# Gathered halves added up in one block of 256 columns, edge counts from a column of ones

**Trace summary.** One profiled execution on the slowest core, in us unless ns is written; L12 is line 12 of the kernel. 1 busy time (PEld: TensorE's weight loads), 2 busy tenths in 40 slices (PEclk: granted clock), 3 DMA queues, 4 the chain that ended last, 5 costly groups with the idle time before them and its releaser, 6 DMA issues.

```text
span 3393.0 us, 53406 instructions
## 1 busy us (share of the span) xinstructions
PE 2227.5 (66%) x9589; PEld 1288.6 (38%) x9590; DVE 1136.1 (33%) x3223; ACT 556.2 (16%) x1269; POOL 1663.1 (49%) x1721
## 2 busy tenths in 40 slices
PE   3565666666677767686323445556667687796998
PEld 1333333434444445453000122223333343455887
DVE  5322222245444456455211112222223333335222
ACT  6222222311111111111000000001111111120110
POOL 2666555455444445453656554454544554421443
PEclk9877777778777788788555666667777888897999
DMA  5433223233222223232333323232333333322552
GB/s 166 137 98 97 85 86 87 77 88 90 82 84 83 76 86 92 77 92 73 87 93 95 99 87 91 87 99 84 104 96 104 100 108 117 108 93 91 166 167 92
DMA packets 154315, 332.55 MB, mean 98 GB/s; under 512 B 34181, under 2 KB 88423, under 8 KB 154245
## 3 DMA queue, kind: packets, MB, share of 16 engines
q0 software_dynamic: 85824, 248.21, 25.2%
q10 hardware_dynamic: 42630, 58.35, 4.9%
q1 hardware_dynamic: 25794, 25.32, 2.4%
HBM read 273.97 MB, written 58.72 MB: 98 GB/s over the span
## 4 chain that ended last, share of the span: by engine, by line
PE 41%; issue 27%; another core or an unknown queue 14%; DVE 6%; DVEq 4%; ACTq 3%; ACT 3%; DMA 2%; POOL 1%; SPq 1%; POOLq 0%
PE bank L389 14%; PE bank L1203 11%; PE bank L1397 6%; PE bank L1385 2%; PE bank L1338 2%; PE bank L1209 2%; PE bank L1304 1%; DVEq L639 1%; DVE S L639 1%; PE bank L1229 1%; DVEq L366 1%; PE bank L1225 1%; POOL G L505 1%; DVEq L82 1%
## 5 line engine op out<-in xcount | busy, mean ns | idle before, releaser
L505 POOL DMA_INDIRECT G<-xh_d,edges x782 | 772.2, 988 | 695.8 <-PE bank L1203 403.7
L505 POOL DMA_INDIRECT G<-hh_d,edges x782 | 755.2, 966 | 710.2 <-PE bank L1203 445.0
L1203 PE MATMUL bank<-G,S 128*128 x1960 | 675.2, 470 | 431.5 <-issue 282.2
L639 DVE SCALAR_TENSOR_TENSOR S<-edges,tv,iota 128x512 f16<-128x512 f16 x490 | 346.2, 749 | 579.9 <-issue 334.1
L1203 PEld LDWEIGHTS bank<-G,S 128*128 128x128 f16 x1960 | 220.2, 112 | 790.5 <-issue 681.3
L1201 PE MATMUL bank<-ones,S 128*128 128x1 f16 x980 | 176.6, 180 | 91.0 <-issue 46.8
L389 PE MATMUL bank<-fw,x1T 128*128 128x512 f32 x392 | 229.9, 715 | 0.0
L389 PE MATMUL bank<-w2r,hT 128*128 128x256 f32 x196 | 76.8, 530 | 109.8 <-ACT hT L1030 56.0
L813 DVE TENSOR_TENSOR res<-res,bank 128x256 f32 (+1 forms) x49 | 20.6, 421 | 375.4 <-remote 198.4
L1201 PEld LDWEIGHTS bank<-ones,S 128*128 128x128 f16 x980 | 99.2, 101 | 111.6 <-issue 66.1
L389 PE MATMUL bank<-x1T,big 128*128 128x128 f32 x392 | 71.2, 337 | 97.8 <-ACT x1T L1087 81.0
(11 more groups left out here) (216 smaller groups left out, 3109.3 us busy)
## 6 DMA issues: line engine op xcount, KB each, us to landing
hx_d<-mbuf ACTq DMA_DIRECT2D x49, 512.0 KB
G<-xh_d,edges POOLq DMA_INDIRECT x782
G<-hh_d,edges POOLq DMA_INDIRECT x782
big<-in_fwd_dram SPq DMA_DIRECT2D x8, 1024.0 KB
qT_d<-abuf ACTq DMA_DIRECT2D x49, 128.0 KB
hh_d<-HL ACTq DMA_DIRECT2D x49, 128.0 KB
mbuf<-qT_d ACTq DMA_DIRECT2D x49, 128.0 KB
hx_d<-res ACTq DMA_DIRECT2D x49, 128.0 KB
```

Source lines behind the costliest of these rows:

```text
L505: e.indirect_dma_start(G[:, r, n % SC, :], None, table, bass.IndirectOffsetOnAxis(ap=srcx[:, n:n + 1], axis=0)).then_inc(d_g[r], 16)
L639: VI.done(e.scalar_tensor_tensor(S[:, u, :, :], dst[:, bass.ds(c * SC, SC)].unsqueeze(2).to_broadcast([P, SC, P]), tv[:, bass.ds(k, 1)], i ...
L1203: ins = e.matmul(AGG[:], S[:, u, j, :], G[:, bass.ds(slot, 1), j, :].rearrange("p a c -> p (a c)"), start=False, stop=False, skip_group_ch ...
```

**Starting point.**

| what | value |
|---|---|
| median of three runs | 3371.03 us |
| profiled execution | 3394.77 us, span 3393.0 us |
| PE, DVE, POOL busy | 66%, 33%, 49% of the span |
| chain that ended last | PE 41%, issue 27%, unknown queue 14%, DVE 6% |
| 100 to 700 us (layer 0, first loop) | PE busy 386.15 us, granted clock 0.76 |
| 700 to 1500 us (layer 0, second loop) | PE busy 566.25 us, granted clock 0.78 |
| 1500 to 2300 us (mostly layer 1, crowded tiles) | PE busy 385.44 us, POOL 433.36 us, granted clock 0.65 |
| 2300 to 3030 us (layer 1, thin tiles) | PE busy 535.94 us, granted clock 0.81 |

**Computes.**

```python
xn = layernorm(x)                                     # x: 6250 x 256, float32
def sage_conv(x, src, dst, Wl, bl, Wr):               # 100000 edges, dst sorted
    agg = segment_sum(x[src], dst, num_segments=6250)
    cnt = segment_sum(ones(100000), dst, num_segments=6250)
    mean = agg / maximum(cnt, 1.0)[:, None]
    return mean @ Wl.T + bl + x @ Wr.T
h = relu(sage_conv(xn, ..., W1l, b1, W1r))            # layer 0
gnn = sage_conv(h, ..., W2l, b2, W2r)                 # layer 1
mix = linear_attention_block(xn)                      # qkv, elu+1, two layernorms, gelu MLP
x = x + gnn + mix
out = x + routed_ffn(layernorm(x))                    # 256 -> 1024 gelu, top 1 of 8 experts
```

**Modification.** The products with the high and with the low half of a gathered row now go into the same 256 columns, as two matmuls per 128 edges in place of one of 512 columns. Each row of `G` in SBUF gets two float16 values more, set to one once by GpSimd; in layer 0 the second matmul reads 257 columns and so leaves the count in column 256. The products that counted are gone. VectorE's mean is one operation instead of two, and fewer columns are cleared for a new tile.

```diff
-        G = sb("G", [P, RING, SC, 2 * C], F16)
+        G = sb("G", [P, RING, SC, 2 * C + 2], F16)
...
-        lo = sb("lo", [P, C])
...
-        xhl = G.rearrange("p a b c -> p (a b) c")[:, 0:GROUP, :]
-        xb = Gf[:, GROUP * C:2 * GROUP * C].rearrange("p (t c) -> p t c", c=C)
+        xhl = G.rearrange("p a b c -> p (a b) c")[:, 0:GROUP, 0:2 * C]
+        xb = Gf[:, GROUP * (C + 1):GROUP * (2 * C + 1)].rearrange("p (t c) -> p t c", c=C)
...
                     e.wait_ge(pe_norm, TILES)
                     e.wait_ge(s_free, 1)
+                    e.memset(G.rearrange("p a b c -> p (a b) c")[:, :, 2 * C:2 * C + 2], 1.0).then_inc(p_ones, 1)
+                    e.wait_ge(p_ones, 1)
...
-                        e.indirect_dma_start(G[:, r, n % SC, :], None, table,
+                        e.indirect_dma_start(G[:, r, n % SC, 0:2 * C], None, table,
                                              bass.IndirectOffsetOnAxis(ap=srcx[:, n:n + 1], axis=0)).then_inc(d_g[r], 16)
...
             def tile_mean(line, t):
                 rc = RC[:, bass.ds(t, 1)]
-                line.done(e.tensor_scalar(lo[:], AGG[:, C:2 * C], rc, None, ALU.mult), "lo")
-                line.wait(e, "lo", t)
-                line.done(e.scalar_tensor_tensor(mean[:], AGG[:, 0:C], rc, lo[:], ALU.mult, ALU.add), "mean")
+                line.done(e.tensor_scalar(mean[:], AGG[:, 0:C], rc, None, ALU.mult), "mean")
...
-                    VM1.done(e.tensor_scalar(cntv[:], CNT[:, 0:1], 1.0, None, ALU.max), "cnt")
+                    VM1.done(e.tensor_scalar(cntv[:], AGG[:, C:C + 1], 1.0, None, ALU.max), "cnt")
...
                 for j in range(SC):
-                    if layer == 0:
-                        e.matmul(CNT[:, 0:1], S[:, u, j, :], ones16[:, 0:1], start=False, stop=False,
-                                 skip_group_check=True)
-                    ins = e.matmul(AGG[:], S[:, u, j, :], G[:, bass.ds(slot, 1), j, :].rearrange("p a c -> p (a c)"),
-                                   start=False, stop=False, skip_group_check=True)
+                    for part, n in ((0, C), (C, C + (layer == 0))):
+                        ins = e.matmul(AGG[:, 0:n], S[:, u, j, :],
+                                       G[:, bass.ds(slot, 1), j, part:part + n].rearrange("p a c -> p (a c)"),
+                                       start=False, stop=False, skip_group_check=True)
                 PI.done(ins, "sum")
...
                     VM1.wait(e, "mean", t)
-                    clear(AGG[:])
-                    clear(CNT[:, 0:1])
+                    clear(AGG[:, 0:C + 1])
...
                     VM2.wait(e, "mean", t)
-                    clear(AGG[:])
+                    clear(AGG[:, 0:C])
```

More of the change, by code:

```diff
@@ L261, in build @@
         d_src, v_dst = sem("d_src"), sem("v_dst")
-        p_setup = sem("p_setup")
+        p_setup, p_ones = sem("p_setup"), sem("p_ones")
         v_setup = Line(sem("v_setup"), [f"s{i}" for i in range(200)])
@@ L275, in build @@
         v_zero = sem("v_zero")
-        VM1 = Line(sem("v_mean1"), ["cnt", "rc", "lo", "mean"])
+        VM1 = Line(sem("v_mean1"), ["cnt", "rc", "mean"])
         AM1 = Line(sem("a_meanT1"), ["mT"])
@@ L286, in build @@
         PB1 = Line(sem("pe_hidden1"), ["tr2", "r2"])
-        VM2 = Line(sem("v_mean2"), ["lo", "mean"])
+        VM2 = Line(sem("v_mean2"), ["mean"])
         AM2 = Line(sem("a_meanT2"), ["mT"])
```

**Outcome.** New time over old: 1.0295, so slower.

The kernel became slower: 3484.07 us against 3375.92 us (medians of ten runs each), a ratio of 1.0295 with a 95% interval of 1.0253 to 1.0336. This ratio and all that follow compare undisturbed runs alone, so they differ a little from the quotient of the medians. The profiled execution of the changed kernel took 3439.65 us, less than any of its ten timed runs (3452.86 at least), and that of the kernel before 3394.77 us, more than its median; so the two traces lie only 45 us apart and show less than the whole loss.

A forecast was written before the change was run, and what follows sets the result against it. The prediction took TensorE to bound most of both layers, with GpSimd's gathers setting the pace only in layer 1's crowded tiles. From 3371 us it took 30 us of gains and added 10 us for layer 1's doubled matmuls: 3351 us, range 3312 to 3390.

The forecast's parts named there:

- No columns are added, so the array's work stays: Items of both layers: 512 columns per 128 edges stay 512 on TensorE, now in two matmuls.
- Weight loads hide: Each matmul of the doubled count in layer 1 has its own weight load, which hides behind 256 columns.
- Register operations cost 10 us, as most of the work runs ahead: Layer 1's doubled matmuls: one 46 ns register operation each, mostly run ahead while TensorE is busy; 10 us for what is not.
- The strongest way to a slower time: Sequencer can't keep up: four more register operations in 490 items, 90 us, 60 exposed; 3401 us. Slower by over 1%: 0.14.
- Gains of 30 us: Layer 0's dropped counting product 14 us, VectorE's shorter work ahead of one-hots 12 us, smaller clears 4 us.
- The 28 us for the counting product: Layer 0: the count costs about 0.03 us, times 980 some 28 us of TensorE, perhaps half on the path.

**Why the prediction was wrong.**

The forecast was 3351 us, a little faster, with 3312 to 3390 us as the range; the kernel takes 3484.07 us, outside the range and on the other side. The main cause is the 980 additional register operations (instructions of TensorE's sequencer, shown as FUSED_REGOPS) that layer 1's matmuls bring, because each matmul takes its operand's address from a register. With the low halves of layer 1 replaced by zeros, the changed kernel is at 0.9981 of the time of before when the zeros have a fixed address, and at 1.0313 when they have a dynamic one; matmuls, weight loads, columns and data of the two are the same.

- *No columns are added, so the array's work stays.* Right. Undisturbed, an item's eight matmuls take 1.05 us, and four of 512 columns took 1.04 us.
- *Weight loads hide.* Right for what was asked of them. With four more loads and one-column matmuls per item of layer 1, and no register operations, the kernel before took 1.0006 of its time.
- *Register operations cost 10 us, as most of the work runs ahead.* This step failed: they cost 112 to 129 us. It priced one at its 46 ns, but the next one in an item starts 124 ns later, with one weight load and matmul behind each as well as with two (medians of 124 and 125 ns). So the sequencer needs 0.99 us for an item of eight (8 x 0.124), while the array, undisturbed, started its eight matmuls 0.11 us apart; with four it needed 0.50 us. The work no longer runs ahead: in the last 140 items of layer 1, the last matmul of an item started 0.97 us after its last register operation in the kernel before, and 0.36 us after it in the changed one (medians). Where one item directly follows another, 1.16 us of branches and table arithmetic lie between the last register operation of the one and the first of the next, in both kernels; that the lead used to cover them is inferred from these figures. The Trainium skill, "Advanced Engine Details and Errata", Sequencer Loop, says that control instructions run in the sequencer's microcode while engine instructions are put into the engine's queue. The Trainium skill, "TensorE: Matmul & The Clock Gate", in "Wait — 56ns, not 53.3ns?", says that with hardware decoding switched on matmuls and weight loads are issued straight to the engine. The trace agrees with both: 124 ns per register operation whether one matmul follows or two, and no measurable cost for a column added at a fixed address.
- *Size.* Two pairs of kernels differ in these operations: the change with layer 1's low halves replaced by zeros, and the kernel before with a one-column product added per 128 edges, each at a fixed address and at addresses of its own from a register. They give 3.3% (1.0313 less 0.9981) and 3.8% (1.0389 less 1.0006) of some 3370 us, so 112 us and 129 us for 980 operations, 0.11 to 0.13 us each. That this is near the pitch of 124 ns (980 x 0.124 us is 122 us) is the sum of several things and not a law. In the traces, two thirds of the loss or more fell on the last 140 items of layer 1: 90 us with the zeros, 93 us with the columns, 80 us with the change itself. There 560 operations at 0.124 us make 69 us, and long ones of about 0.7 us each, 6 to 11 with four operations per item and 31 to 37 with eight, add some 20 us. In the first 105 items, the crowded tiles, 420 operations more cost 48, 42 and 6 us; the kernels with four operations per item differ by up to 29 us there, so how much was hidden is not shown.
- *The strongest way to a slower time* had the right mechanism at the wrong size: four more register operations per item over both layers, at 46 ns, two thirds exposed, 60 us. Layer 1 alone lost 112 to 129 us.
- *Gains of 30 us.* Not seen. VectorE's second operation went, 47 us of it, but TensorE's waits for one-hots did not fall: 148.5 us before, 169.0 us after. The 28 us for the counting product is also somewhat large by its own row: (1.04 - 0.17)/4 is nearer 0.22 us than 0.21, which leaves 22 us. With only layer 0 changed, where the counting product went, the ratio is 1.003 (0.9991 to 1.0069). The kernel with the low halves of layer 1 left out for zeros at a fixed address has all the gains and stands at 0.9981 (0.9944 to 1.0018), so at most 19 us (0.56% of 3366 us) came of them, net of what layer 0's own additional register operations cost.

Two things stay open. Layer 0 got 980 more register operations too and lost no time that can be measured (1.003 with layer 1 put back); whether gains there paid for them or they were hidden was not taken apart. And why some operations of the sequencer take 0.7 us is not known. The kernel before has such steps too, and the packets of the larger instruction queue are 53 in both traces while slow operations of layer 1's item matmuls rose from 57 to 126.

**What to carry to other kernels.**

In a loop with operands addressed by registers, count the sequencer's instructions as well as the array's columns, and price each by the distance from start to start in the trace, not by its duration. Cutting one matmul into two doubles that count even where the array's time and the weight loads don't change; here one shared address for four matmuls cost 0.56% and four addresses of their own 3.89%. Work saved on another engine bought little here: VectorE's 47 us and the counting product together gave at most 19 us net. And idle time on "issue" ahead of the critical engine does not say where a longer instruction stream is paid: 245.3 us of it lay in layer 1's first 105 items, which lost 6 us by the change, and 25.6 us in the other 140, which lost 80 us.

**What the runs showed of the hardware that was not expected.**

- Register operations of TensorE's sequencer follow each other 124 ns apart though each is shown as 46 ns, with one matmul and load between them (median 124 ns) or two (125 ns).
- Weight loads and matmuls of one column, at a fixed address, added 980 times to layer 1 changed the time by 0.06%, within its interval.
- In some stretches of both kernels TensorE's sequencer goes in steps of about 0.7 us per few instructions, arithmetic and branches included. In the item shown, five of eight register operations took 0.68 to 0.71 us. Yet most of the time lost by the change, 80 of 86 us in the two traces, fell outside the crowded tiles, which hold 89 of the 126 such operations of layer 1's item matmuls.
